# A gated feed-forward kernel: the order and the queue of its first loads, its warm-up, and the place of its second cond product

### What does this kernel compute?

```python
scale = cond @ norm_w.T + 1.0                      # (16, 256)
ms = mean(x * x, axis=-1, keepdims=True)           # x: (16, 256, 256)
h = x * (scale[:, None, :] * rsqrt(ms + EPS))
u = h @ up_w.T                                     # up_w: (2048, 256)
val, gate = split(u, 2, axis=-1)
h = val * gelu(gate)                               # exact gelu
hq = act_quant(h)                                  # per row, to 8 bits
wq = weight_quant(down_w)                          # to -1, 0, 1, by mean(abs(down_w))
return hq @ wq.T + x                               # down_w: (256, 1024)
```

### What does the change do?

All first loads are issued from SyncE's queue, in the order of need. The cond and norm data come in two pieces, each with the norm columns of one slice, and the first weight slice in two halves of 256 columns. The warm-up is five long and one short product with none between the cond products. The first cond product has 128 columns instead of 16 and comes after it; the second follows the first six products on the first half slice. Tiles 2 and 3 of the first block run together, and ScalarE makes the high parts of the second batch's x.

```diff
 ROUND_FP16 = ROUND + 0x6600
-WARM_LONG, WARM_SHORT, WARM_LAST = 3, 2, 2
+WARM_LONG, WARM_SHORT = 5, 1
 RSQRT_SEED = float(0x5F3759DF)
...
         cond_norm_sb = sb("cond_norm_sb", [C, batches + D], F32)
-        cond_sb = cond_norm_sb[:, 0:batches]
+        COND_FIRST = [slice(0, batches + P), slice(batches + P, batches + D)]
         norm_sb = cond_norm_sb[:, batches:batches + D].rearrange("c (k p) -> c k p", k=K)
...
+        FIRST_PIECES = [(0, slice(0, BLOCK // 2)), (0, slice(BLOCK // 2, BLOCK)), (1, slice(0, BLOCK))]
+        EXTRA = len(FIRST_PIECES) - K
         LAST_PARTS = [slice(0, BLOCK // 2), slice(BLOCK // 2, BLOCK)]
...
-            for k in range(K):
+            def load_cond(k):
+                sp.dma_start(cond_norm_sb[:, COND_FIRST[k]], cond_norm_t[:, COND_FIRST[k]]).then_inc(cond_loaded[k], 16)
+
+            def load_first_columns(k):
                 sp.dma_start(xt_sb[:, 0, k, 0:TOK], x_cols[0, :, k, 0:TOK]).then_inc(xt_first_loaded[k], 16)
-            sp.dma_start(up_sb[:, 0, 1, :], up_t[:, 0, 1, :]).then_inc(up_first_loaded[1], 16)
+
+            load_cond(0)
+            load_first_columns(0)
+            for n, (k, columns) in enumerate(FIRST_PIECES[0:EXTRA + 1]):
+                sp.dma_start(up_sb[:, 0, k, columns], up_t[:, 0, k, columns]).then_inc(up_first_loaded[n], 16)
+            load_cond(1)
+            load_first_columns(1)
+            sp.dma_start(up_sb[:, 0, 1, :], up_t[:, 0, 1, :]).then_inc(up_first_loaded[EXTRA + 1], 16)
             sp.dma_start(xt_sb[:, 0, :, TOK:body_tokens], x_cols[0, :, :, TOK:body_tokens]).then_inc(xt_loaded, 16)
...
+            def scale_product(k):
+
+                pe.wait_ge(cond_loaded[k], 16)
+                nc.tensor.matmul(scale_ps[k][:, 0:P], norm_sb[:, k, :], cond_norm_sb[:, 0:P], start=True, stop=True)\
+                    .then_inc(scale_ps_ready, 1)
+
             def first_body():
-                def sums(tiles, n, k, x_parts, up_part, start, stop):
+                def sums(tiles, n, k, x_parts, up_part, start, stop, columns=slice(0, BLOCK)):
                     for j in tiles:
                         out, tokens = pairs[j][n % 2], slice((j % per_batch) * P, (j % per_batch + 1) * P)
-                        mm = nc.tensor.matmul(out[:, :], x_parts[:, j // per_batch, k, tokens], up_part[:, n, k, :],
+                        mm = nc.tensor.matmul(out[:, columns], x_parts[:, j // per_batch, k, tokens],
+                                              up_part[:, n, k, columns],
                                               start=start, stop=stop)
                         if stop:
                             mm.then_inc(val_ready if n % 2 else gate_ready, 1)
                 def sums_of(tiles, n):
                     for k in range(K):
-                        pe.wait_ge(up_hi_ready, n * K + k + 1)
+                        pe.wait_ge(up_hi_ready, EXTRA + n * K + k + 1)
                         sums(tiles, n, k, xs_hi, up_hi, k == 0, False)
                         sums(tiles, n, k, xs_lo, up_hi, False, False)
-                        pe.wait_ge(up_lo_ready, n * K + k + 1)
+                        pe.wait_ge(up_lo_ready, EXTRA + n * K + k + 1)
                         sums(tiles, n, k, xs_hi, up_lo, False, k == K - 1)
+                for n, (k, columns) in enumerate(FIRST_PIECES):
+
+                    pe.wait_ge(xs_hi_ready, k + 1)
+                    pe.wait_ge(up_hi_ready, n + 1)
+                    sums((0, 1), 0, k, xs_hi, up_hi, n == 0, False, columns)
+                    pe.wait_ge(xs_first_ready, k + 1)
+                    sums((0, 1), 0, k, xs_lo, up_hi, False, False, columns)
+                    pe.wait_ge(up_lo_ready, n + 1)
+                    sums((0, 1), 0, k, xs_hi, up_lo, False, k == K - 1, columns)
+                    if n == 0:
+                        scale_product(1)
                 for k in range(K):
-                    pe.wait_ge(xs_hi_ready, k + 1)
-                    pe.wait_ge(up_hi_ready, k + 1)
-                    sums((0, 1), 0, k, xs_hi, up_hi, k == 0, False)
-                    pe.wait_ge(xs_first_ready, k + 1)
-                    sums((0, 1), 0, k, xs_lo, up_hi, False, False)
-                    pe.wait_ge(up_lo_ready, k + 1)
-                    sums((0, 1), 0, k, xs_hi, up_lo, False, k == K - 1)
-                pe.wait_ge(xs_ready, 1)
-                sums_of((2,), 0)
-                sums_of((3,), 0)
+                    pe.wait_ge(xs_second_ready, k + 1)
+                    sums((2, 3), 0, k, xs_hi, up_hi, k == 0, False)
+                    sums((2, 3), 0, k, xs_hi, up_lo, False, False)
+                    if k < K - 1:
+                        pe.wait_ge(xs_first_ready, K + 1)
+                    else:
+                        pe.wait_ge(xs_ready, 1)
+                    sums((2, 3), 0, k, xs_lo, up_hi, False, k == K - 1)
                 pe.wait_ge(scale_ready, K)
...
-            pe.wait_ge(cond_loaded, 16)
-            for k in range(K):
-                nc.tensor.matmul(scale_ps[k][:, 0:batches], norm_sb[:, k, :], cond_sb, start=True, stop=True)\
-                    .then_inc(scale_ps_ready, 1)
-                warm_up(1, BLOCK)
-            warm_up(WARM_LAST, P)
+            scale_product(0)
             first_body()
...
             def high_parts(n):
+                act.wait_ge(up_loaded[n - 1], 16)
                 for k in range(K):
-                    if n == 0:
-                        act.wait_ge(up_first_loaded[k], 16)
-                    elif k == 0:
-                        act.wait_ge(up_loaded[n - 1], 16)
                     nc.scalar.activation(up_hi[:, n, k, :], up_sb[:, n, k, :], ACT.Copy).then_inc(up_hi_ready, 1)
...
-            act.dma_start(cond_norm_sb[:, :], cond_norm_t).then_inc(cond_loaded, 16)
-            act.dma_start(up_sb[:, 0, 0, :], up_t[:, 0, 0, :]).then_inc(up_first_loaded[0], 16)
             act.wait_ge(bias_ready, 1)
             nc.scalar.activation(gelu[:, 0, 0:1], round_bias[:, :], ACT.Gelu)
-            high_parts(0)
+            for n, (k, columns) in enumerate(FIRST_PIECES):
+                act.wait_ge(up_first_loaded[n], 16)
+                nc.scalar.activation(up_hi[:, 0, k, columns], up_sb[:, 0, k, columns], ACT.Copy).then_inc(up_hi_ready, 1)
+
+            act.wait_ge(scale_ready, K)
+            act.wait_ge(xt_loaded, 16)
+            for k in range(K):
+                nc.scalar.activation(xs_hi[:, 1, k, :], xt_sb[:, 0, k, TOK:body_tokens], ACT.Copy,
+                                     scale=scale_sb[:, k, 1:2]).then_inc(xs_second_ready, 1)
             high_parts(1)
...
                                                ALU.mult, ALU.subtract).then_inc(xs_first_ready, 1)
+
+            def second_low_parts():
+
+                for k in range(K):
+                    dve.wait_ge(xs_second_ready, k + 1)
+                    nc.vector.scalar_tensor_tensor(xs_lo[:, 1, k, :], xt_sb[:, 0, k, TOK:body_tokens],
+                                                   scale_sb[:, k, 1:2], xs_hi[:, 1, k, :].bitcast(F32),
+                                                   ALU.mult, ALU.subtract)\
+                        .then_inc(xs_first_ready if k < K - 1 else xs_ready, 1)
...
             nc.vector.memset(warm[:, :].bitcast(F32), 0.0).then_inc(warm_ready, 1)
-            for k in range(K):
-                first_scaled_parts(k)
-                dve.wait_ge(up_hi_ready, k + 1)
-                nc.vector.tensor_tensor(up_lo[:, 0, k, :], up_sb[:, 0, k, :], up_hi[:, 0, k, :].bitcast(F32),
-                                        ALU.subtract).then_inc(up_lo_ready, 1)
-            dve.wait_ge(xt_loaded, 16)
-            scaled_parts(0, 1, False)
+            for n, (k, columns) in enumerate(FIRST_PIECES):
+                if columns.start == 0:
+                    first_scaled_parts(k)
+                dve.wait_ge(up_hi_ready, n + 1)
+                nc.vector.tensor_tensor(up_lo[:, 0, k, columns], up_sb[:, 0, k, columns],
+                                        up_hi[:, 0, k, columns].bitcast(F32), ALU.subtract).then_inc(up_lo_ready, 1)
+            second_low_parts()
             low_parts(1)
```

More of the change, by code:

```diff
@@ L132, in gated_ffn @@
                    3: xt_sb[:, :, :, :].rearrange("p o k t -> p (o k t)")[:, (bodies - 2) * K * body_tokens:]}
-        cond_loaded = sem("cond_loaded")
-        up_first_loaded = [sem(f"up_first_loaded{k}") for k in range(K)]
+        cond_loaded = [sem(f"cond_loaded{k}") for k in range(K)]
+        up_first_loaded = [sem(f"up_first_loaded{n}") for n in range(len(FIRST_PIECES))]
         up_loaded = [sem(f"up_loaded{n}") for n in range(1, UP_BLOCKS)]
@@ L169, in gated_ffn @@
         xs_first_ready = sem("xs_first_ready")
+        xs_second_ready = sem("xs_second_ready")
         xs_ready = sem("xs_ready")
@@ L697, in scaled_parts @@
                     xt = xt_sb[:, bass.ds(i, 1), k, tokens].rearrange("p o t -> p (o t)")
-                    dve.wait_ge(xs_hi_ready, b * K + k + 1)
```

(3 more changed lines are left out.)

### Where does the old version spend its time?

One profiled execution on the slowest core, in us unless ns is written; L12 is line 12 of the kernel. 1 busy time (PEld: TensorE's weight loads), 2 busy tenths in 40 slices (PEclk: granted clock), 3 DMA queues, 4 the chain that ended last, 5 costly groups with the idle time before them and its releaser, 6 DMA issues.

```text
span 217.4 us, 4247 instructions
## 1 busy us (share of the span) xinstructions
PE 211.2 (97%) x1061; PEld 170.2 (78%) x1061; DVE 185.5 (85%) x413; ACT 143.1 (66%) x205; POOL 23.9 (11%) x121
## 2 busy tenths in 40 slices
PE   5799999999999999999999999999999999999995
PEld 2588888887888888788888788888888888887884
DVE  1678889999989998989789897889879897998875
ACT  2374799999675787468566685568754686775511
POOL 1000231000400032001400022000410014000000
PEclk9999999999999999999999999999999999999999
DMA  5982001674458435864587457745484353445444
GB/s 157 376 335 109 0 5 57 163 217 98 96 103 245 129 89 145 260 160 98 146 236 192 97 146 214 209 97 145 104 265 114 80 137 84 133 97 143 101 101 145
DMA packets 74972, 31.67 MB, mean 146 GB/s; under 512 B 64528, under 2 KB 65616, under 8 KB 74832
## 3 DMA queue, kind: packets, MB, share of 16 engines
q1 hardware_dynamic: 74736, 31.21, 53.0%
q10 hardware_dynamic: 224, 0.33, 0.6%
HBM read 19.47 MB, written 12.06 MB: 145 GB/s over the span
## 4 chain that ended last, share of the span: by engine, by line
PE 95%; DMA 3%; ACT 0%; ACTq 0%; DVE 0%; issue 0%
PE val_ps L441 34%; PE gate_ps L441 34%; PE y_ps L467 12%; PE gate_ps L397 4%; PE y_ps L397 3%; PE val_ps L397 3%; DMA up_sb<-up_t 3%; PE setup_ps L441 2%; PE spare_ps L441 1%; PE spare_ps L397 1%; PE setup_ps L397 1%; PE val_ps L546 0%; PE spare_ps L467 0%; PE val_ps L531 0%; ACT up_hi L603 0%; ACTq L652 0%
## 5 line engine op out<-in xcount | busy, mean ns | idle before, releaser
L564 ACT ACTIVATE gelu<-gate_ps,rs 128x512 f32<-128x512 f32 x58 | 39.0, 675 | 47.9 <-PE gate_ps L441 43.2
L747 DVE TENSOR_TENSOR h<-val_ps,gelu 128x512 f32<-128x512 f32 x57 | 39.2, 688 | 12.3 <-PE val_ps L441 8.1
L441 PE MATMUL val_ps<-up_hi,xs_hi 128*128 128x512 f32 (+1 forms) x108 | 44.1, 408 | 0.0
L441 PE MATMUL val_ps<-up_hi,xs_lo 128*128 128x512 f32 (+1 forms) x108 | 42.1, 390 | 0.0
L441 PE MATMUL val_ps<-up_lo,xs_hi 128*128 128x512 f32 (+1 forms) x108 | 42.0, 389 | 0.0
L441 PE MATMUL gate_ps<-up_hi,xs_hi 128*128 128x512 f32 x108 | 42.0, 389 | 0.0
L441 PE MATMUL gate_ps<-up_lo,xs_hi 128*128 128x512 f32 x108 | 42.0, 389 | 0.0
L441 PE MATMUL gate_ps<-up_hi,xs_lo 128*128 128x512 f32 x108 | 42.0, 389 | 0.0
L583 ACT ACTIVATE h_int<-h_round 128x1024 bf16<-128x1024 f32 x30 | 40.9, 1364 | 1.0
L573 ACT ACTIVATE h_round<-h,round_bias,quant 128x1024 f32<-128x1024 f32 x28 | 34.9, 1245 | 7.7 <-DVE quant L790 7.3
L804 DVE STREAM_TRANSPOSE h_blocks<-h_int 128x512 int32<-128x512 int32 x30 | 33.4, 1113 | 1.4 <-ACT h_int L583 0.6
(11 more groups left out here) (131 smaller groups left out, 235.1 us busy)
## 6 DMA issues: line engine op xcount, KB each, us to landing
block_rows<-h_blocks SPq DMA_DIRECT2D x30, 256.0 KB, 2.4
h_q<-block_rows SPq DMA_DIRECT2D x120, 64.0 KB, 2.7
x_sb<-x_rows SPq DMA_DIRECT2D x8, 512.0 KB, 4.7
xt_sb<-x_cols SPq DMA_DIRECT2D x7, 512.0 KB, 5.6
y_rows<-x_sb SPq DMA_DIRECT2D x14, 256.0 KB, 2.3
up_sb<-up_t SPq DMA_DIRECT2D x3, 512.0 KB, 8.5
down_sb<-down_t SPq DMA_DIRECT2D x1, 1024.0 KB, 5.9
y_rows<-x_sb SPq DMA_DIRECT2D x4, 128.0 KB, 1.8
```

What stands on the lines that cost most here:

```text
L441: mm = nc.tensor.matmul(out[:, 0:columns.stop - columns.start], x_part, up_part[:, n, k, columns], start=(m == 0), stop=(m == len(every) - 1))
L564: nc.scalar.activation(gelu[:, gelu_slot(i, j, c), :], pair(i, j, c)[0][:, :], ACT.Gelu, scale=rs[:, j:j + 1]).then_inc(gelu_ready, 1)
L747: nc.vector.tensor_tensor(rows[:, columns], pair(i, j, c)[1][:, :], gelu[:, gelu_slot(i, j, c), :], ALU.mult)\
```

### What were the times without the change?

| what | value |
|---|---|
| median of 3 runs | 218.06 us (216.85 to 218.08) |
| profiled execution, its own time | 219.19 us |
| its span in the trace | 217.4 us |
| TensorE busy | 211.2 us, 97% of the span |
| VectorE busy | 185.5 us, 85% |
| ScalarE busy | 143.1 us, 66% |
| share of TensorE in the chain that ended last | 95% |
| share of DMA in that chain | 3% |
| median time to landing of the 512 KB weight blocks | 8.5 us |

### What was expected?

TensorE was taken to set the end behind the start; an earlier start and full rate near 9 us win 2.8 us, of which 2.4 us was kept: 218.06 - 2.4 = 215.7 us, range 214.4 to 217.5 us.

### Faster or slower?

The kernel needs nearly the same time, 0.39% more.

| | before | after |
|---|---|---|
| median, 18 runs each, same chip | 217.38 us (216.69 to 218.84) | 218.44 us (217.94 to 219.51) |
| profiled execution, its own time | 219.19 us | 217.94 us |
| its span in the trace | 217.4 us | 216.1 us |
| TensorE busy | 211.2 us | 211.4 us |

The ratio after to before is 1.0039, with a 95% interval of 1.0023 to 1.0054: slower by 0.4%. The two traces say the opposite, 216.1 against 217.4 us. The trace of before is of an execution slower than any of its 18 timed runs, that of after of one as fast as the fastest of its 18. So the traces alone must not be subtracted.

The account below looks back on a forecast made before the run.

Parts of the forecast that it names:

- 0.4 us aside for waits: Whole kernel: of 2.8 us won at the end of the gate products not all is kept; 2.4 us was taken.
- Once the products begin it runs without a break: TensorE behind the start: it sets the end, so at most what the first products win is won.
- products start near 5.2 us: TensorE's first products: the first half slice lands by the time the scaled columns are ready, at 5.19 us.
- 2.4 us earlier: TensorE's first products: start moves from 7.57 us to near 5.2 us.
- The full rate near 9 us and the 24 gate products done near 12.8 us: First block on TensorE: steadier work ends the half rate near 9 us; gate products end near 12.8 instead of 15.6 us.
- no earlier full rate: TensorE's first products: the case that the full rate comes no earlier, winning about 1.1 us.
- stays where it was, so the first gelu stays near 15.3 us: Load of x and ScalarE: the row factors hang on x's load, taken as unmoved, so the first gelu stays too.
- the way to the other side: Single queue: x lands a microsecond later, gelu and down sum follow, slow rate lasts; lead used up, 218.3 us.
- a lead above 2.5 us turns into a wait at the down sum: Down weights' sum on ScalarE: ends 1.4 us before its product, moves up about a microsecond; a larger lead waits.

### Why was the prediction wrong?

**Outcome.** The forecast was 215.7 us (214.4 to 217.5 us), faster by 1.1%; measured were 218.44 us against 217.38 us, slower by 0.39%. Three terms make up the miss of 2.74 us (218.44 - 215.7). The point of departure is 1.13 us: the gain was read from a trace of a 219.19 us execution and subtracted from a median of 218.06 us. The first products are 1.11 us: the gate products ended 1.51 us later than forecast, at 14.31 us, of which the forecast had set 0.4 us aside for waits. The last 0.50 us is the distance from the changed kernel's traced execution (217.94 us) to its median, where waits of TensorE come in.

**Main cause of the slower time.** The loads that come behind the first ones land later when everything is issued from one queue and in more pieces: x 1.3 to 3.5 us later, by the first squares at 12.54 to 13.98 us in four traces of the new load order (the unchanged new kernel twice, without its warm-up, with a fuller one) against 10.49 to 11.22 us in three of the old one (once without its warm-up). ScalarE and VectorE make the first row factors from x, all of the first gelus hang on them, and the sum over the down weights stands behind these on ScalarE. A TensorE that starts earlier can therefore arrive at the product of that sum before it is ready, and waits. Two traces of the changed kernel show it: by the timelines TensorE began its val products at 14.15 us in the first and at 14.12 us in the one without warm-up, but the down sum began at 24.99 us in the first and, because x came 1.4 us later, at 26.38 us in the second. There TensorE waited 0.6 us for it, and the span was 217.1 instead of 216.1 us. With a fuller warm-up it was the same: 26.44 us, a wait of 0.7 us and a span of 217.2 us.

With ScalarE's first sums of squares freed from x and from the second weight block, the changed kernel's median fell from 219.17 to 218.38 us on one chip, where the kernel before took 218.23 us. By means that is 0.63 us (0.14 to 1.10 us) of the 0.72 us by which the changed kernel was slower there. This prices the two late loads together, not x alone. The one unchanged execution traced on that chip, 218.53 us, lost only about 0.15 us at that product, so how the 0.63 us is spread over the executions is not shown.

**Why there was no gain to set against it.** The waits are not the whole of the 1.06 us. The time of a traced execution is its span plus 1.8 us, and in three traces of the old load order the span is the end of the first block's gate products plus 201.8 us. By these figures the median of the kernel before, 217.38 us, stands for gate products that end near 13.8 us; that is an estimate. In the changed kernel's first trace, as fast as its fastest timed execution and without a wait behind the first products, they ended at 14.31 us. So on that chip 0.56 us of the loss (217.94 against 217.38 us) was there before any wait: most executions of the kernel before start better than the one that the forecast was read from, and the changed kernel's gate products give the rest of its lead back, at half rate, in pieces and with a second cond product of 0.72 us among them.

**"Once the products begin it runs without a break", said of TensorE: right before, wrong after.** In three traces of the old load order the span ended 201.8 us after the first block of products. In the changed kernel this holds for the one execution traced first. Of the others, the one without warm-up waited 0.6 us and the one with a fuller warm-up 0.7 us at the down sum, and the unchanged kernel traced again lost about 1.0 us at several places. With the squares freed from the late loads it holds again.

**That products start near 5.2 us: right.** The first started at 5.19 us, 5.33 us in a second trace. But "2.4 us earlier" was counted from a trace of before that was slower than all 18 runs timed beside the change. In a second trace the first weight slice landed at 6.08 instead of 6.77 us, and the kernel took 218.2 instead of 219.19 us. So 1.13 us of the gain was already in the median of 218.06 us from which it was subtracted, and beside the change the kernel before took 217.38 us, another 0.68 us less.

**The full rate near 9 us and the 24 gate products done near 12.8 us: wrong, 14.31 us.** The granted clock reads 1.00 in every stretch, yet the 512 column products were 0.43 us apart (1.2 GHz) at first and 0.227 us (2.4 GHz) later. The switch came near 11.2 us, after six microseconds of almost unbroken products, so the earlier products ran longer at half rate. No row had shown a switch as early as 9 us. The forecast also left out the second cond product as time of TensorE's (0.72 us in the chain) and the pieces: the products that took 5.29 us took 6.38 us with these. Its own price for no earlier full rate, about 1.1 us won, was close to the 1.28 us that the two traces are apart at the end of the gate products. The Trainium skill says in "TensorE: Matmul & The Clock Gate", section "What's actually happening", that the count of slow products varies from run to run of one kernel, and advises "don't fit to a specific cold count". The traces agree: the switch stood near 12.4 and 10.9 us in two traces of the kernel before, and near 11.2 and 10.2 us in two of the changed one.

**That the load of x "stays where it was, so the first gelu stays near 15.3 us": wrong, and the step behind the waits.** The load's place among the loads stayed, but its issue moved from 3.50 to 5.93 us because nine loads instead of five now stand ahead of it in its queue, and it landed later by up to 3.5 us; the gelu came at 16.59 us in the first trace and at 17.97 us without the warm-up. Just this was given as the way to the other side (x a microsecond later, 218.3 us), and the range, which ended at 217.5 us, left it out. That 218.3 us is close to the measured 218.44 us is partly luck: it is 0.24 us above the 218.06 us it was counted from, while the measured loss is 1.06 us. The Trainium skill says in "DMA: Bandwidth & Descriptors", section "Issuing engines are not separate DMA queues", that issuing from several engines saves only the issuing time, "usually small relative to the DMA itself". Here the issuing time is not small: it moved the issue of x by 2.43 us, beside 6.6 us from its issue to the first squares on it (5.93 to 12.54 us).

**That a lead above 2.5 us turns into a wait at the down sum: the right place, a threshold too high.** It counted on 1.4 us of slack and on ScalarE moving up about a microsecond. In the first trace the down sum moved up 0.74 us, and a lead of 1.28 us left 0.86 us of slack. In the trace without warm-up it moved back 0.65 us (26.38 against 25.73 us), and at nearly the same lead TensorE waited.

**What stays open.** The one queue and the cuts into pieces were not priced apart in time: with the one queue alone on the kernel before, the squares began at 12.19 us and the time did not change (218.27 against 218.23 us, ratio 1.0002, 0.9971 to 1.0033). The second cond product among the products was read from the traces and not run by itself, nor was ScalarE's new work on the second batch's x. In the first trace that work took 0.91 us, and ScalarE stood idle for 1.56 us behind it until the second weight block landed, so there it did not hold up the chain.

### What carries over to other kernels?

An earlier start of the bottleneck engine is worth only what its next suppliers can follow: before moving the first loads, walk along the engine that feeds the bottleneck to its second and third input, and ask when those land. Loads of later need are pushed back by each issue put ahead of them in their queue; here four more issues moved x's from 3.50 to 5.93 us. And where a start depends on a landing, one trace is one draw: set its own time beside the median before taking durations from it.

### What was not expected of the hardware?

- Warm-up products on zeros did not bring the full rate any earlier in these traces. Without any, the 512 column products of the changed kernel went from 0.43 to 0.23 us apart near 11.1 us; with two more than usual, which kept TensorE busy almost unbroken from 1.20 us on, near 11.0 us. The times show no gain of the warm-up either: without it the kernel before took 218.69 us against 218.47 us (ratio 1.0015, 0.9983 to 1.0046), and on the same chip the changed kernel took 218.74 us without it and 218.79 us with the fuller one.
- The same weight slice, issued at 1.33 or 1.34 us from ScalarE's queue, landed after 5.44, 4.74 and 4.10 us in three executions, the last without warm-up. The first product moved with it, by 0.70 and 1.33 us, and the time fell by 0.99 and 1.94 us. The rest of the fall came from a half rate that ended earlier, near 12.4, 10.9 and 10.0 us.
- One queue moved 152 GB/s at 2 to 4 us and 226 GB/s at 6 to 8 us, where two queues moved 268 and 342 GB/s. With the one queue alone, the loads not cut, it was 167 and 227 GB/s.
